# Second cross attention: one shift round of four 32-row tiles for two key tiles, behind the v rounds

### Which function is being tuned?

```python
def cross_attention(x, context, gamma, ctx_gamma, W_q, W_kv, W_out):
    B, N, D = x.shape
    xq = layer_norm(x, gamma)
    c = layer_norm(context, ctx_gamma)
    q = (xq @ W_q).reshape(B, N, HEADS, DIM_HEAD).transpose(0, 2, 1, 3) * SCALE
    kv = c @ W_kv
    k, v = (kv[..., :DIM_HEAD], kv[..., DIM_HEAD:])
    sim = jnp.einsum('bhid,bjd->bhij', q, k)
    attn = jax.nn.softmax(sim, axis=-1)
    out = jnp.einsum('bhij,bjd->bhid', attn, v)
    out = out.transpose(0, 2, 1, 3).reshape(B, N, INNER)
    return out @ W_out
...
y = x + parallel_block(x, ptb_gamma, W_fused, W_attn_out, W_ff_out)
return cross_attention(y, context, ca_gamma, ca_ctx_gamma, W_q, W_kv, W_out)
```

### What does the change do?

The shift and pad rounds of the two key tiles of a pair become one round of four 32-row tiles. It is issued for the pair that follows, behind the v rounds and ahead of the ring event at point 2 (behind it if that event is a sums round), and it waits for the exponentials of the pair before. Each score tile keeps three rounds. Ring point 0 moves into the second score tile, behind its first round, and takes maxima only. The turn is due one step later, writes both halves of the queries into 64 rows (eight transposes become eight accumulating matmuls with rows1 shifted by 32), and ACT copies it to the upper and the lower 64 rows in two instructions.

```diff
 def ring_events1():
...
-    events += [(max_due1(PER1 * h + PER1 - 1) + 1 if h else 0, "turn", h, 0) for h in range(H)]
+    events += [(max_due1(PER1 * h + PER1 - 1) + 2 if h else 0, "turn", h, 0) for h in range(H)]
...
-            if EVENTS1[min(e + (point == 0), len(EVENTS1) - 1)][0] <= due:
+            if EVENTS1[min(e + (point == 0), len(EVENTS1) - 1)][0] <= due and (point or EVENTS1[e][1] == "max"):
...
-    return ("c_shifted" if kind == "turn" else "c_sum_read"), h + 1
+    return ("c_shifted", 2 * h + 2) if kind == "turn" else ("c_sum_read", h + 1)
...
-        rows1 = sb("rows1", [P, 2 * NT // 2, HD1], F16)
+        rows1 = sb("rows1", [P, 2, 4 * HD1 + 32], F16)
...
             def turn1(h):
 
                 pe.wait_ge(sem("m1_final"), h + 1)
-                for t in range(NT):
-                    f = t // 4
-                    last = mm(pair_m[64 * f:64 * f + 64, 0, (t % 4) * P:(t % 4 + 1) * P], rows1[:, t, :], ident16[:, :])
+                flat1 = rows1[:, :, :].rearrange("p f r -> p (f r)")
+                for t in range(4):
+                    for f in range(2):
+                        at = f * (4 * HD1 + 32) + t * HD1 - 32 * f
+                        last = mm(pair_m[0:64, 0, t * P:(t + 1) * P], flat1[:, at:at + HD1], ident16[:, :], f == 0, f == 1)
                 last.then_inc(sem("c_turned"), 1)
...
-            def scores1(n):
+            def shifts1(n0):
+
+                pe.wait_ge(sem("c_shifted"), 2 * ((n0 + 1) // KT + 1))
+                if n0:
+                    pe.wait_ge(sem("p1_exp"), n0)
+                for n in (n0, n0 + 1):
+                    h, kt = divmod(n, KT)
+                    for f in range(2):
+                        at = 64 * (n % 2) + 32 * f
+                        r = slice(at, at + 32)
+                        mm(ps_s[:, n % 2, f * HALF:(f + 1) * HALF], k_one[r, kt // (KT - 1), :], q_one[h % 2][r, :], True, False)
+
+            def scores1(n, ring=-1):
 
                 h, kt = divmod(n, KT)
                 if kt == 0:
-                    pe.wait_ge(sem("c_shifted"), h + 1)
                     pe.wait_ge(sem("qc_split"), h + 1)
-                if n >= 2:
-                    pe.wait_ge(sem("p1_exp"), n - 1)
                 ks = slice(kt * P, (kt + 1) * P)
-                for i in range(4):
+                for i in range(3):
+                    if i == 1 and ring >= 0:
+                        ring_event1(ring)
                     for f in range(2):
                         r = slice(64 * f, 64 * f + 64)
-                        k = (k_one[r, kt // (KT - 1), :], k1[r, ks], k1[r, ks], k2[r, ks])[i]
-                        q = (q_one[h % 2][r, :], qh[r, h, :], ql[r, h, :], qh[r, h, :])[i]
-                        last = mm(ps_s[:, n % 2, f * HALF:(f + 1) * HALF], k, q, i == 0, i == 3)
+                        k = (k1[r, ks], k1[r, ks], k2[r, ks])[i]
+                        q = (qh[r, h, :], ql[r, h, :], qh[r, h, :])[i]
+                        last = mm(ps_s[:, n % 2, f * HALF:(f + 1) * HALF], k, q, False, i == 2)
                 last.then_inc(sem("s1_mm"), 1)
...
+            shifts1(0)
             for n in range(0, KTS1, 2):
                 scores1(n)
-                if RING1[n, 0] >= 0:
-                    ring_event1(RING1[n, 0])
-                scores1(n + 1)
+                scores1(n + 1, RING1[n, 0])
                 if RING1[n, 1] >= 0:
                     ring_event1(RING1[n, 1])
                 for m in PVS1[n]:
                     pv1(m)
-                if RING1[n, 2] >= 0:
+                sums_now = RING1[n, 2] >= 0 and EVENTS1[RING1[n, 2]][1] == "sums"
+                if sums_now:
+                    ring_event1(RING1[n, 2])
+                if n + 2 < KTS1:
+                    shifts1(n + 2)
+                if RING1[n, 2] >= 0 and not sums_now:
                     ring_event1(RING1[n, 2])
...
                 if kind == "turn":
                     act.wait_ge(sem("c_turned"), h + 1)
-                    act.activation(q_one[h % 2], pair_m[:, 0, :], ACT.Copy).then_inc(sem("c_shifted"), 1)
+                    for half in range(2):
+                        act.activation(q_one[h % 2][64 * half:64 * half + 64, :], pair_m[0:64, 0, :], ACT.Copy)\
+                            .then_inc(sem("c_shifted"), 1)
```

More of the change, by code:

```diff
@@ L1123, in reduce1 @@
                     part = mpart1[:, h % 2, :].rearrange("p (t c f) -> p f t c", f=2, c=NCH)
-                    dve.tensor_reduce(rows1[:, :, 0].rearrange("p (f t) -> p f t", f=2), part, AX.X, ALU.max, negate=True)\
+                    at = rows1[:, :, 0:4 * HD1].rearrange("p f (t r) -> p f t r", r=HD1)[:, :, :, 0]
+                    dve.tensor_reduce(at, part, AX.X, ALU.max, negate=True)\
                         .then_inc(sem("m1_final"), 1)
@@ L1474, in _ @@
                 exp1(n + 1)
-                if RING1[n, 0] >= 0:
-                    read_ring1(RING1[n, 0])
                 if RING1[n, 1] >= 0:
@@ L1513, in _ @@
             pool.wait_ge(sem("rows1_set"), 1)
-            pool.memset(rows1[:, :, 1], 1.0).then_inc(sem("rows1_set"), 1)
+            pool.memset(rows1[:, :, 0:4 * HD1].rearrange("p f (t r) -> p f t r", r=HD1)[:, :, :, 1], 1.0).then_inc(sem("rows1_set"), 1)
             pool.wait_ge(sem("const_in"), 16 * 5)
@@ L1637, in laid_out @@
     o["k2_rows"] = k2_rows
-    k_one = np.zeros((2, HD1, 2, P), np.float16)
+    k_one = np.zeros((4, 32, 2, P), np.float16)
     k_one[:, 0] = 1
```

### What did one profiled run look like?

How to read it: one execution, slowest core, us unless ns; L and a number is a source line. 1 busy time by engine, 2 the same in 40 slices (tenths; PEclk the granted TensorE clock), 3 DMA queues, 4 the chain that set the end, 5 groups by cost and what they waited for, 6 DMA issues and landing times.

```text
span 3600.6 us, 54265 instructions
## 1 busy us (share of the span) xinstructions
PE 3230.0 (90%) x21028; PEld 1042.1 (29%) x21028; DVE 2737.4 (76%) x3420; ACT 1936.0 (54%) x2235; POOL 1629.5 (45%) x1055
## 2 busy tenths in 40 slices
PE   7988888888888889986999999999999999999993
PEld 3411111111111353332333333333333333333332
DVE  5589999999996546767777777777777777777636
ACT  4457777777778745442444444444444444444441
POOL 4210000000000205772667777777777777777770
PEclk8689999999999989998999999999999999999996
DMA  1010000000000000000000000000000000000000
GB/s 59 1 39 1 1 1 1 1 1 1 1 1 1 22 14 1 0 0 12 1 1 1 1 1 1 1 1 1 1 1 1 1 1 1 1 1 1 1 1 6
DMA packets 8046, 16.72 MB, mean 5 GB/s; under 512 B 993, under 2 KB 4322, under 8 KB 7682
## 3 DMA queue, kind: packets, MB, share of 16 engines
q1 hardware_dynamic: 7810, 13.49, 1.1%
HBM read 12.97 MB, written 0.52 MB: 4 GB/s over the span
## 4 chain that ended last, share of the span: by engine, by line
PE 72%; DVE 19%; issue 5%; ACT 2%; POOL 1%; DMA 0%; SPq 0%; DVEq 0%; POOLq 0%; ACTq 0%
PE ps_o L420 30%; PE ps_s L420 26%; PE ps_m L420 12%; DVE mpart L954 6%; DVE arena_a L1118 5%; PE ps_t L420 4%; DVE mpart L956 2%; DVE mx L1050 1%; ACT probs L1307 1%; ACT arena_b L1307 1%; DVE ps_t L1140 1%; DVE recip L1155 1%; DVE arena_b L1042 0%; POOL arena_d L1565 0%; POOL arena_e L349 0%
## 5 line engine op out<-in xcount | busy, mean ns | idle before, releaser
L1118 DVE TENSOR_REDUCE arena_a<-ps_m 128x2 f32<-128x988 f32 x798 | 942.6, 1181 | 373.5 <-PE ps_m L420 370.4
L1457 ACT ACTIVATE probs<-ps_s 128x1024 f32<-128x1024 f32 x408 | 404.8, 1022 | 613.8 <-PE ps_s L420 613.8
L954 DVE TENSOR_REDUCE mpart<-ps_m 128x2 f32<-128x988 f32 x551 | 649.8, 1179 | 66.1 <-PE ps_m L420 33.8
L420 PE MATMUL ps_s<-arena_b,arena_c 64*128 64x512 f16 x4896 | 663.4, 377 | 0.0
L1457 ACT ACTIVATE arena_a<-ps_s 128x1024 f32<-128x1024 f32 x408 | 404.8, 1021 | 332.7 <-PE ps_s L420 332.7
L1307 ACT ACTIVATE probs<-ps_s 128x1024 f32<-128x1024 f32 x408 | 401.6, 1023 | 145.8 <-PE ps_s L420 144.7
L1307 ACT ACTIVATE arena_b<-ps_s 128x1024 f32<-128x1024 f32 x408 | 400.1, 1022 | 82.6 <-PE ps_s L420 81.8
L1530 POOL MEMSET shift_rows<- 128x512 f16 x1 | 0.5, 524 | 907.0 <-DVE arena_b L952 907.0
L420 PE MATMUL ps_o<-probs,arena_a 128*64 128x512 f32 x1632 | 410.2, 609 | 0.0
L956 DVE TENSOR_REDUCE mpart<-ps_t 128x1 f32<-128x494 f32 x553 | 368.2, 666 | 52.0 <-PE ps_m L420 17.9
L420 PE MATMUL ps_o<-arena_a 128*64 128x512 f32 x1632 | 401.1, 600 | 0.0
(11 more groups left out here) (251 smaller groups left out, 3432.1 us busy)
## 6 DMA issues: line engine op xcount, KB each, us to landing
arena_c<-in_ctx_t SPq DMA_DIRECT2D x4, 816.0 KB, 7.4
arena_e<-in_wq_s SPq DMA_DIRECT2D x1, 1024.0 KB, 4.8
arena_d<-in_qw SPq DMA_DIRECT2D x1, 576.0 KB, 4.8
x<-in_x SPq DMA_DIRECT2D x1, 512.0 KB, 4.2
arena_e<-in_wff SPq DMA_DIRECT2D x1, 512.0 KB, 5.6
arena_d<-in_wo_s SPq DMA_DIRECT2D x1, 512.0 KB, 4.1
arena_d<-in_wq_c SPq DMA_DIRECT2D x1, 512.0 KB, 3.4
arena_d<-in_wo_c SPq DMA_DIRECT2D x1, 512.0 KB, 4.3
```

Of the source, the lines that this page charges most:

```text
L420: return pe.matmul(o, l, r, start=start, stop=stop, skip_group_check=True)
L954: dve.tensor_reduce(mpart0[:, b % 2, i:i + 2], max_pair0, AX.X, ALU.max).then_inc(sem("m0_free"), 1)
L1118: dve.tensor_reduce(mpart1[:, h % 2, 2 * p:2 * p + 2], pair1(e)[:, :, 0:MW], AX.X, ALU.max).then_inc(sem("m1_free"), 1)
L1457: act.activation(probs1[n % NSLOT1], ps_s[:, n % 2, :], ACT.Exp).then_inc(sem("p1_exp"), 1)
```

### How fast was the old version?

| | |
|---|---|
| time, median of 3 (lowest to highest) | 3598.87 us (3597.88 to 3604.14) |
| the profiled execution, its own time | 3602.44 us |
| its span | 3600.6 us |
| mean granted TensorE clock | 0.964 |
| PE busy in 2100 to 3000 us (second cross attention) | 863.71 of 900 us |
| DVE busy there | 696.90 us |
| ACT busy there | 412.18 us |
| POOL busy there | 657.48 us |

### What was predicted before the run?

The prediction took the ring between TensorE's maxima rounds and VectorE's reads as the bound in the second cross attention. It summed 8 + 5 + 17 - 6 = 24 us saved, giving 3575 us, between 3546 and 3594.

### Did it help?

About level: a run takes 0.33% more time than it did.

The changed kernel takes 3623.09 us (median of 20 runs) and the kernel before 3605.0 us (median of 20 runs, the three of the table before among them): a ratio of 1.0033, 95% interval 1.0017 to 1.0049. The forecast was 3575 us. The profiled executions span 3612.3 and 3600.6 us. What follows accounts for the 11.7 us between these two executions; the medians are 18.1 us apart, and nothing here places the other 6 us.

The account below looks back on a forecast made before the run.

Parts of the forecast that it names:

- TensorE alone does not set the pace, a ring does: Second cross attention: one PSUM pair holds the next head's maxima, so each maxima round waits for VectorE's read of the last.
- The forecast floor: Second cross attention, ordinary pair: the next maxima round cannot start before about 1.66 us; it started after 1.95, slack 0.29.
- The whole 90 us: Second cross attention: one 0.22 us round saved in each of 408 pairs, if TensorE alone set the pace.
- An ordinary pair falls from 4.12 to about 4.04 us: Second cross attention: the stretch over the scores shrinks by 0.43 us, more than its slack; about 200 pairs gain 0.04 each.
- some hundredths: Second cross attention: what a switch between 32-row and 64-row tiles may cost, in us.
- A pair with two additions gains nothing: Second cross attention, one pair in three: VectorE reads the second maxima late, ending 4.10 us after the first was made.
- The last head keeps 0.2 us a pair, 5 us: Last head of the second cross attention: no maxima to make, so 26 pairs keep their 0.2 us, 5 us.
- The head boundaries give 17 us and lose 6: Head boundaries: copy waits of turn and sums rounds go, 17 us; extra maxima rounds and second turn copies cost about 6.
- The strongest way to the other side: Second cross attention: tile height change costs 0.2 us a pair, lengthening the ring 0.1 us in 380 pairs; 3615 us; slower 0.12.
- the 8 us of gain: Second cross attention: about 200 ordinary pairs gain 0.04 us each.

### Why was the prediction wrong?

The cause of the slowdown: an ordinary pair of key tiles takes 4.18 us instead of 4.12. Between two maxima rounds TensorE works either over the scores or over the v rounds, and a pair is one stretch of each kind. The change takes two rounds (0.43 us) out of the stretch over the scores, and puts one round back into the stretch over the v rounds. The first stretch can give only 0.28 us, because the next maxima round must wait until VectorE has read the last one (1.67 us from round to round, the floor of the ring). The second grows by 0.34 us, because the round of 32-row tiles is followed by 64-row tiles and that change of height costs TensorE 0.11 us on top of the round's 0.22. 0.34 - 0.28 = 0.06 us a pair, 21 us of loss over the 380 pairs with maxima (by the means, 4.200 against 4.144 us). Gains elsewhere, 5.6 us at the head boundaries and 2 us in the last head, hid a part of it. Runs showed each part:

- With VectorE's read cut from 1.19 to 0.67 us, the changed kernel's pair is 4.01 us, while the kernel before stays at 4.12 us with the same cut. So the floor is real. The changed kernel stands on it in every ordinary pair, the kernel before only in the one pair in three where VectorE has two additions, and there by 0.03 us.
- With a shift round of two 64-row tiles in the same place the pair is 4.07 us, with two 32-row tiles 4.17 us. It is the height that costs, not the number of tiles and not the place.
- With the merged round alone moved back behind the maxima round the pair is 4.12 us, the second cross attention is 26 us shorter than in the changed kernel (1763.2 against 1789.2 us), and the kernel takes 3588.17 us against 3623.09.

Point by point:

- **TensorE alone does not set the pace, a ring does.** Right. The forecast floor was 1.66 us, and 1.67 was measured. The whole 90 us that 408 saved rounds seem to be worth were never to be had.
- **An ordinary pair falls from 4.12 to about 4.04 us, and a change of tile height costs "some hundredths".** This is the step that failed. The terms of the pair were right but for the height change, priced at 0.04 us and measured at 0.11. It lies in the stretch without slack, so all of it counts, and it turned a gain of 0.04 us into a loss of 0.06. The Trainium skill, "TensorEngine Tiling (Array Packing)", section Key Properties, states that changing the tiling mode drains the TensorE, as against changing only the tile. The traces agree in kind: rounds of the same height start 0.22 us apart, and 0.31 and 0.33 us apart across a change.
- **The price stood in the trace of the kernel before.** A maxima round there is followed by a v round, of another tile shape, after 0.30 us instead of 0.22. It is not the type that costs: a 128-column matmul in bfloat16 is followed by one in float32 after 0.05 us where the tile stays 128 by 128, and after 0.15 us where it goes to 128 by 64:

```profile
2803.52 0.37 PE L420 MATMUL ps_m<-arena_c,arena_b 64*128 64x494 f16 x2
2803.82 1.94 PE L420 MATMUL ps_o<-arena_a 128*64 128x512 f32 x8
...
1334.56 0.22 PE L420 MATMUL ps_m<-mask_qk,identb 128*128 128x128 bf16 x1
1334.61 1.08 PE L420 MATMUL ps_s<-xt,arena_e 128*128 128x512 f32 x2
...
1391.32 0.22 PE L420 MATMUL ps_m<-mask_qk,identb 128*128 128x128 bf16 x1
1391.47 1.08 PE L420 MATMUL ps_o<-probs,arena_d 128*64 128x512 f32 x4
```

- **A pair with two additions gains nothing.** Near: it went from 4.15 to 4.18 us. The longer stretch over the v rounds now gives VectorE the time for both, and such a pair stands on the same floor as the others.
- **The last head keeps 0.2 us a pair, 5 us.** The sign was right, the size was half: 0.10 us in an undisturbed pair and about 2 us in all, for the same reason.
- **The head boundaries give 17 us and lose 6.** The mechanism was right: the 19.4 us of waits for ACT's copies of turn and sums vanished, and the 28 pairs around those events fell from 182.9 to 149.4 us. But 34 pairs instead of 20 now hold an extra maxima round (one a head more; the prediction reckoned with 3 a head), and each takes 6.04 us instead of 5.79. Net 5.6 us, not 11. With the merged round moved behind the maxima round, where the ordinary pair is as before, the net is 14.6 us and the kernel takes 3588.17 us (0.9959 of before, 0.9935 to 0.9983). So this part of the change is worth some 15 us once the merged round is out of its way.
- **The strongest way to the other side.** It was named as it came, a change of tile height that lengthens the ring, with twice its size. It got 12 chances in 100. Its sum was off: 3575 us with the 8 us of gain gone and 0.1 us lost in 380 pairs is 3621 us, not 3615.

What an extra maxima round costs is settled only in part. The 34 pairs with one took 6.04 us each in the changed kernel, 5.90 with two 64-row tiles in the shift round, 5.68 with the merged round behind the maxima round, and 4.92 with the short read. So the height change has 0.14 us in it, and the place of the merged round and VectorE's read have the larger shares. That the floor is met twice in such a pair fits these numbers but was not isolated.

### What carries over to other kernels?

When two engines hand one buffer back and forth, write down the round trip and the work that lies in each half of it. Work taken out of a half is worth its slack above the round trip and no more, and work moved to the other half is paid in full. Count a change of tile height between neighbouring rounds as work too: here it was 0.09 us down and 0.11 us up, so a lone round of four 32-row tiles among 64-row tiles gave back nearly the whole round that it saved. Behind the v rounds it gave back half: the shape changes there anyway, and only the change behind it was new. Look for such a change in the trace that you have before you price a new one.

### What did the hardware show that was not expected?

- A height change costs the same with two tiles in the round (0.32 us to the next start) as with four (0.33 us), beside 0.22 us at the same height.
- A round of four 32-row tiles takes hardly longer than one of two: the step over the v rounds was 2.51 us with four and 2.50 with two.
- The step from the last v round (tiles of 128 by 64, float32) to the next round is 0.53 us, against 0.43 us between v rounds, and it is the same whether 64-row tiles follow (kernel before) or 32-row tiles (changed kernel).
- The maxima read cost outside the ordinary pairs more than I had seen: with 0.52 us less of it per round, the 34 pairs with an extra maxima round fell by 1.12 us each, a little over two reads' worth.
